# Adding half of an expert layer's outputs to x by per-token gates, in a kernel of eight transformer blocks on one core

## The diff under test

In q = 2, experts 0 to 15 stay in eight weighed units (S: spread and weigh, E: product); experts 16 to 31 go through eight direct units (D). A direct unit is four experts on two tiles of 128 tokens: for each tile one product with the tokens as stationary operand and the four experts' weights as 512 moving columns, into a PSUM slot with the tokens on the partitions; VectorE then adds each expert's 128 columns to x, times the token's gate as a scalar per partition. The gates of q = 2 are kept whole and multiplied once by the layer's tanh. All sixteen products of q = 2 stand ahead of the turn to q = 3 (before, the last three stood behind it), and the gating of q = 3 is cut in three pieces, two of them behind direct adds. q = 3 keeps its 16 weighed units.

```diff
@@ -249,11 +249,24 @@
 LEAD = 3
 
 
-def rest_units(q, part):
-
-    if q == 3:
-        return (range(0, 2), range(2, 3), range(3, 16 - BESIDE))[part]
-    return (range(0, 5), range(5, 10), range(10, 13))[part]
+MIXED0 = 8
+FIRST_UNITS = [
+    ["S0", "S1", "D0", "E0", "S2", "D1"],
+    ["E1", "S3", "D2", "E2", "S4", "D3", "E3"],
+    ["S5", "D4", "E4", "S6", "D5", "E5", "S7", "D6", "E6", "E7", "D7"],
+]
+
+
+def first_units(part):
+
+
+    for step in FIRST_UNITS[part]:
+        yield step[0], int(step[1:])
+
+
+def rest_units(part):
+
+    return (range(0, 2), range(2, 3), range(3, 16 - BESIDE))[part]
 
 
 def walk(head, tail, stats, turn, project, rest, finale):
@@ -358,6 +371,10 @@
     keys = [("a0", i) for i in range(4)]
     for q in range(12):
         n = {"attn": UNITS.get(q // 2), "moe0": 16, "lowrank": 2, "attn2": 1, "fp8": 0}[kind(q)]
+        if q == 2:
+            for part in range(3):
+                keys += [("d", n) if what == "D" else (2, n) for what, n in first_units(part) if what != "E"]
+            continue
         if q == 3:
             keys += [(3, i) for i in range(16 - BESIDE + LEAD)]
             for what, b, n in head_steps(4):
@@ -1121,15 +1138,26 @@
                               start=True, stop=True)
                 last.then_inc(s_full[S_USE[q, n][0]], 1)
 
+            def direct(n):
+
+                wait_s_free(pe, "d", n)
+                for c in range(2):
+                    tt, e = 2 * (n % 2) + c, 2 * MIXED0 + 4 * (n // 2)
+                    last = mm(slot("d", n)[:, 2 * c:2 * c + 2, :].rearrange("p g c -> p (g c)"),
+                              xnT[0][:, 128 * tt:128 * tt + 128],
+                              w_exp0[:, e:e + 4, :].rearrange("p e d -> p (e d)"), start=True, stop=True)
+                last.then_inc(s_full[S_USE["d", n][0]], 1)
+
             def expert_unit(q, n):
 
                 wait_s_read(pe, q, n)
                 if n == 0:
                     pe.wait_ge(o_free, O_USE[q, 0])
+                final = (MIXED0 if q == 2 else 16) - 1
                 for i in range(2):
-                    e = 2 * n + i
-                    last = mm(psO[:, :], w_exp0[:, e, :], weighed[n % 4][:, i, :], start=e == 0, stop=e == E0 - 1)
-                last.then_inc(o_full if n == 15 else mixed, 1)
+                    last = mm(psO[:, :], w_exp0[:, 2 * n + i, :], weighed[(n + MIXED0 * (q - 2)) % 4][:, i, :],
+                              start=n + i == 0, stop=n + i == final + 1)
+                last.then_inc(o_full if n == final else mixed, 1)
 
             def begin_experts(q):
                 turn_gates(q)
@@ -1137,8 +1165,9 @@
                     pe.wait_ge(loaded["sel0"], 16)
                     pe.wait_ge(loaded["w_exp0"], 16)
                 wait_t_read(pe, ("gates", q))
-                for n in range(LEAD):
-                    spread(q, n)
+                if q == 3:
+                    for n in range(LEAD):
+                        spread(q, n)
 
             def lowrank_unit(q, n):
                 wait_s_free(pe, q, n)
@@ -1272,12 +1301,19 @@
                         begin_experts(q)
                         pe.wait_ge(loaded["sq"], 16)
                         pe.wait_ge(loaded["rows"], 16)
-                    for n in rest_units(q, part):
+                    for what, n in first_units(part) if q == 2 else ():
+                        if what == "S":
+                            spread(q, n)
+                        elif what == "E":
+                            expert_unit(q, n)
+                        else:
+                            direct(n)
+                        if what != "S" and todo:
+                            prepare(todo.pop(0))
+                    for n in rest_units(part) if q == 3 else ():
                         expert_unit(q, n)
                         if n + LEAD < 16:
                             spread(q, n + LEAD)
-                        if todo:
-                            prepare(todo.pop(0))
                 elif k == "lowrank" and part == 0:
                     key = ("q1", q)
                     bank = begin_t(key)
@@ -1310,8 +1346,6 @@
                 if k == "attn":
                     run_steps(tail_steps(q))
                 elif k == "moe0":
-                    for n in range(13, 16) if q == 2 else ():
-                        expert_unit(q, n)
                     key = ("fin", q)
                     bank = begin_t(key)
                     pe.wait_ge(o_free, O_USE[q, 0] + 1)
@@ -1584,6 +1618,8 @@
                 xs = x[:, TILES * (q % 2):TILES * (q % 2) + TILES, :].rearrange("p t d -> p (t d)")
                 tick(v.scalar_tensor_tensor(xs, mixed3.rearrange("p m c -> p (m c)"),
                                             tg[:, X_SCALE[6]:X_SCALE[6] + 1], xs, ALU.mult, ALU.add))
+
+            gating3 = []
 
             def gating(q):
 
@@ -1636,28 +1672,51 @@
                 parts_of = (gate0_parts if first else gate_parts[:, q % 2]).rearrange("p t (i e) -> p t i e", i=3)
                 if q == 3:
                     wait_t_full(dve, ("gates", 2))
+                    settle()
                 for i in range(2):
                     link(v.tensor_copy(pb, g))
                     tick(v.tensor_copy(parts_of[:, :, i, :], pb))
-                    rest_of = parts_of[:, :, 2, :] if i == 1 else g
+                    rest_of = parts_of[:, :, 2, :] if i == 1 else hit[:, 1, :, 0:ne]
                     last = v.tensor_tensor(rest_of, g, pb, ALU.subtract)
                     if i == 0:
                         link(last)
+                        whole, g = g, hit[:, 1, :, 0:ne]
                 last.then_inc(gate_ready, 1)
                 dve.wait_ge(gate_ready, {2: 1, 3: 2, 14: 3, 15: 4}[q])
+                if q == 2:
+                    s = X_SCALE[1]
+                    link(v.tensor_scalar(whole, whole, tg[:, s:s + 1], None, ALU.mult))
 
             def weigh(q, n):
 
                 wait_s_full(dve, q, n)
-                if n >= 4:
-                    dve.wait_ge(mixed, 15 * (q - 2) + n - 3)
-                elif q == 3 and n == 3:
+                use = n + MIXED0 * (q - 2)
+                if use == MIXED0 + 3:
                     dve.wait_ge(o_full, O_USE[2, 0] + 1)
-                elif q == 3:
-                    dve.wait_ge(mixed, 13 + n)
+                elif use >= 4:
+                    dve.wait_ge(mixed, use - 3 if use < MIXED0 + 3 else use - 4)
                 src = slot(q, n).rearrange("p (i g) c -> p i (g c)", i=2)
-                v.tensor_tensor(weighed[n % 4], src, xnT[q % 2][:, :].unsqueeze(1).broadcast_to([128, 2, HT]),
+                v.tensor_tensor(weighed[use % 4], src, xnT[q % 2][:, :].unsqueeze(1).broadcast_to([128, 2, HT]),
                                 ALU.mult).then_inc(s_free[S_USE[q, n][0]], 1)
+
+            def add_direct(n):
+
+
+                wait_s_full(dve, "d", n)
+                settle()
+                for k in range(4):
+                    for c in range(2):
+                        tt, e = 2 * (n % 2) + c, 2 * MIXED0 + 4 * (n // 2) + k
+                        if k > 0:
+                            dve.wait_ge(dve_done, chain[0] - 1)
+                        last = v.scalar_tensor_tensor(x[:, tt, :],
+                                                      slot("d", n)[:, 2 * c + k // 2, 128 * (k % 2):128 * (k % 2) + 128],
+                                                      gate[:, 0, tt, e:e + 1], x[:, tt, :], ALU.mult, ALU.add)
+                        if (k, c) != (3, 1):
+                            tick(last)
+                last.then_inc(s_free[S_USE["d", n][0]], 1)
+                settle()
+                wait_s_read(dve, "d", n)
 
             def quantise(src, scale, tmp, dst, sig):
 
@@ -1712,9 +1771,12 @@
                         v.tensor_copy(parts[:, 1, :], left[:, :]).then_inc(done, 1)
                         dve.wait_ge(done, first + 2)
                         v.tensor_tensor(parts[:, 2, :], left[:, :], parts[:, 1, :], ALU.subtract).then_inc(done, 1)
-                elif k == "moe0":
+                elif q == 2:
                     for _ in gating(q):
                         pass
+                elif q == 3:
+                    gating3.append(gating(q))
+                    next(gating3[0])
 
             def head(q):
                 b, k = q % 2, kind(q)
@@ -1778,10 +1840,14 @@
                 elif k == "attn":
                     run_steps(rest_steps(q, part))
                 elif k == "moe0":
-                    if q == 2 and part == 0:
-                        for n in range(LEAD):
+                    for what, n in first_units(part) if q == 2 else ():
+                        if what == "S":
                             weigh(q, n)
-                    for n in rest_units(q, part):
+                        elif what == "D":
+                            add_direct(n)
+                            if n in (5, 6):
+                                next(gating3[0], None)
```

(1 more changed line is left out.)

## The computation

```python
def _L0_ffn_ref(x, router_w, expert_weights):
    logits = jnp.einsum('bsh,eh->bse', x, router_w)
    rw = jax.nn.softmax(logits, axis=-1).reshape(T, E)
    x_flat = x.reshape(T, H)
    vals, idx = jax.lax.top_k(rw, TOP_K)
    w_masked = jnp.zeros_like(rw).at[jnp.arange(T)[:, None], idx].set(vals)

    def body(acc, we):
        w_e, W_e = we
        return (acc + x_flat * w_e[:, None] @ W_e, None)
    out_flat, _ = jax.lax.scan(body, jnp.zeros((T, H), dtype=x.dtype), (w_masked.T, expert_weights))
    return out_flat.reshape(B, S, H)
...
x = x + jnp.tanh(g_xattn[0]) * _L0_xattn_ref(_layernorm(x, axis=-1), ctx_1024, ...)
x = x + jnp.tanh(g_ffn[0]) * _L0_ffn_ref(_layernorm(x, axis=-1), L0_ffn_router_w, L0_ffn_expert_weights)
x = x + jnp.tanh(g_xattn[1]) * _L1_xattn_ref(_layernorm(x, axis=-1), ctx_1024, ctx_1024, fside, mask, ...)
...
```

## Where the time went without the edit

| | |
|---|---|
| time, median of 3 runs | 543.05 us (540.75 to 545.61) |
| the profiled execution | 541.09 us, span 539.1 us |
| mean granted TensorE clock | 0.827 |
| PE busy | 413.3 us (77%) |
| DVE busy | 278.9 us (52%) |
| ACT busy | 204.9 us (38%) |
| chain that ended last, by engine | PE 58%, DVE 18%, ACT 11%, DMA 5%, issue 4%, POOL 3% |

### Its profile

How to read it: one execution, slowest core, us unless ns; L and a number is a source line. 1 busy time by engine, 2 the same in 40 slices (tenths; PEclk the granted TensorE clock), 3 DMA queues, 4 the chain that set the end, 5 groups by cost and what they waited for, 6 DMA issues and landing times.

```text
span 539.1 us, 5516 instructions
## 1 busy us (share of the span) xinstructions
PE 413.3 (77%) x1764; PEld 218.5 (41%) x1764; DVE 278.9 (52%) x676; ACT 204.9 (38%) x646; POOL 55.3 (10%) x52
## 2 busy tenths in 40 slices
PE   3968988799899954967489894861555888989996
PEld 3757866345444532534344333531221112233432
DVE  2354354635667957665641224436677453465443
ACT  1547651424110655888384232110110327424221
POOL 4024346201000000000000001000000000000000
PEclk9989989899999996868586677555575589989999
DMA  8960000022004333753000000000004000000000
GB/s 270 359 176 0 1 1 1 6 55 67 0 1 97 94 95 65 179 143 127 0 1 2 0 0 1 0 0 24 1 0 93 10 1 5 1 0 1 1 19 19
DMA packets 30646, 25.83 MB, mean 48 GB/s; under 512 B 2290, under 2 KB 28995, under 8 KB 30484
## 3 DMA queue, kind: packets, MB, share of 16 engines
q1 hardware_dynamic: 29000, 24.67, 16.5%
q10 hardware_dynamic: 1618, 0.82, 0.5%
HBM read 23.18 MB, written 2.19 MB: 47 GB/s over the span
## 4 chain that ended last, share of the span: by engine, by line
PE 58%; DVE 18%; ACT 11%; DMA 5%; issue 4%; POOL 3%; SPq 1%; DVEq 0%; ACTq 0%; POOLq 0%
PE psO L1131 8%; PE psS L1159 6%; ACT probs L1984 5%; PE psT L910 4%; PE psO L927 2%; PE psS L887 2%; DVE xn L1469 2%; POOL rstd L2221 2%; PE psT L1286 2%; DMA parts_scratch<-parts 2%; DVE negmax L1503 2%; PE psS L1119 2%; DVE negmax L1552 2%; ACT pT L1871 2%; DVE stats L1456 2%
## 5 line engine op out<-in xcount | busy, mean ns | idle before, releaser
L1984 ACT ACTIVATE probs<-scores_sb,negmax 128x154 f32<-128x154 f32 x136 | 61.7, 561 | 53.7 <-DVE negmax L1503 45.0
L1131 PE MATMUL psO<-pT,experts 128*128 128x512 f32 x128 | 62.0, 610 | 0.0
L1659 DVE TENSOR_TENSOR pT<-psS,xnT 128x1024 f32<-128x1024 f32 x32 | 38.6, 1221 | 28.1 <-PE psS L1119 25.0
L2221 POOL TENSOR_TENSOR rstd<-vareps,expo 128x4 f32<-128x4 f32 x16 | 16.1, 1007 | 354.1 <-DVE vareps L1461 354.1
L910 PE MATMUL psT<-const,probs 128*128 128x128 f32 x192 | 37.6, 328 | 4.7 <-ACT pT L1871 4.6
L1159 PE MATMUL psS<-xnT,experts 128*128 128x512 f32 x72 | 36.0, 623 | 0.2 <-DVE bias L1758 0.2
L910 PEld LDWEIGHTS psT<-const,probs 128*128 128x128 f32 x192 | 30.9, 213 | 7.8 <-ACT pT L1871 7.4
L904 PE MATMUL psM<-const,probs 128*104 128x128 f32 x48 | 15.5, 323 | 22.8 <-ACT pT L1871 17.5
L1984 ACT ACTIVATE probs<-psS,negmax 128x154 f32<-128x154 f32 x64 | 26.7, 551 | 16.5 <-DVE negmax L1503 16.5
L1552 DVE TENSOR_REDUCE negmax<-psS 128x4 f32<-128x616 f32 x32 | 24.1, 793 | 16.4 <-PE psS L1029 15.9
L1131 PEld LDWEIGHTS psO<-pT,experts 128*128 128x128 f32 x128 | 23.3, 192 | 19.9 <-issue 17.5
(11 more groups left out here) (265 smaller groups left out, 717.8 us busy)
## 6 DMA issues: line engine op xcount, KB each, us to landing
bias<-in_fside SPq DMA_DIRECT2D x8, 1232.0 KB, 6.8
early<-parts_scratch SPq DMA_DIRECT2D x21, 128.0 KB, 3.8
experts<-in_w_exp SPq DMA_DIRECT2D x1, 2048.0 KB, 11.3
parts_scratch<-parts SPq DMA_DIRECT2D x9, 128.0 KB, 1.7
sq<-in_sq SPq DMA_DIRECT2D x1, 704.0 KB, 12.6
phi<-in_phi SPq DMA_DIRECT2D x1, 616.0 KB, 11.5
experts<-in_w1T SPq DMA_DIRECT2D x1, 576.0 KB, 7.6
experts<-in_w3T SPq DMA_DIRECT2D x1, 576.0 KB, 6.9
```

Source lines behind the costliest of these rows:

```text
L1131: last = mm(psO[:, :], w_exp0[:, e, :], weighed[n % 4][:, i, :], start=e == 0, stop=e == E0 - 1)
L1659: v.tensor_tensor(weighed[n % 4], src, xnT[q % 2][:, :].unsqueeze(1).broadcast_to([128, 2, HT]), ALU.mult).then_inc(s_free[S_USE[q, n][0]], 1)
L1984: last = a(probs[:, ring, :, g], src[:, g, 0:SK], ACT.Exp, bias=negmax[:, ring, g:g + 1], accum_out=totals[:, g:g + 1])
L2221: g.tensor_tensor(rstd[:, :], vareps[:, :], expo[:, :], ALU.pow).then_inc(rstd_ready, 1)
```

## Timing with the edit

The edit cost 1.2% of the run time.

The changed kernel takes 548.55 us (median of 10 runs, 543.37 to 553.43), the kernel before 541.25 us (10 runs, 537.15 to 545.61): a ratio of 1.0118, 95% interval 1.0067 to 1.0168, so 1.2% slower, some 6.4 us. The ratio is of fast runs alone, without those in a slower state at a lower clock, and so smaller than the 7.3 us between the two medians. The forecast was 540.8 us, range 537.5 to 544.5, and the time lies above it. The profiled execution of the changed kernel took 547.77 us, its span 545.6 us against 539.1 us.

A forecast was written before the change was run, and what follows sets the result against it. TensorE was taken to bound the stage. Eight spreads save it 3.4 us, the added VectorE work hides, and about 2.2 us (0.4%) passes on, giving 540.8 us, range 537.5 to 544.5.

The forecast's parts named there:

- TensorE is the bound of the stage, and eight spreads of 0.43 us go: First half of the expert layer: TensorE sets the pace; eight spreads go, 3.4 us of its work.
- A direct add takes 2.2 us on VectorE and hides behind TensorE: Direct units: eight adds take 2.2 us a unit, adding 8 us to VectorE, which has 13 us idle.
- The split gating might break the adds and make VectorE the bound: Direct units: dependent adds take 4 us or more each unit, time about 549 us; over 1% slower has chance 0.07.
- The turning of the gates comes 1.6 us later, and the addition to x 2 to 2.5 us earlier: End of the first half: all sixteen products precede the turning, 1.6 us later; addition to x 2 to 2.5 us earlier.
- The gain of the stage passes on, about 2.2 us: Following layer: it starts from the addition to x, so about 2.2 us, 0.4%, passes on.

## Afterwards

### Why the prediction was wrong

The main cause of the slower time is one order of work that the forecast did not follow through ScalarE. With the gating of the second half cut in three, the subtraction that releases its exponentials came at 137.0 us, behind the sixth direct add. ScalarE stood 13.3 us at that exponential, with the copy of the projected keys behind it; TensorE's next preparation needed that copy's PSUM bank, waited 4.2 us from 133.97 us on, and then worked to 145 us at the lower clock (0.51 granted). With that one subtraction moved into the first piece, and nothing else changed, the kernel took 540.9 us, 0.9988 of the kernel before (0.9956 to 1.002), against 1.0118 for the change as made: the wait and the slow stretch behind it were gone. A second run that left ScalarE held just as long and only moved TensorE's blocked preparation behind the seventh weighed product gave 1.0025 (0.9981 to 1.0068), also without the wait.

The forecast was 2.2 us or 0.4% below a base of 543.05 us, the median of 3 runs; over 10 runs the kernel before took 541.25 us. So the forecast's number stood on a base 1.8 us too high; as a change, 0.4% faster was forecast and 1.2% slower measured.

Point by point:

- *TensorE is the bound of the stage, and eight spreads of 0.43 us go.* Right. With the subtraction moved, TensorE is busy all 33.30 us from 112 us to the turning of the gates, with which its work for the second half begins, at a clock of 1.00.
- *A direct add takes 2.2 us on VectorE and hides behind TensorE.* Right: 2.16 us in every unit, and VectorE waited for TensorE ahead of twelve of the sixteen units. Leaving out half of the adds gave a ratio of 1.0077 (1.0041 to 1.0114), not clearly less than the 1.0118 of the change as made, and the wait for the copy of the keys was still there, 3.1 us.
- *The split gating might break the adds and make VectorE the bound.* This was the forecast's way to a slower time, and it named the wrong engine. The cut left the adds at 2.16 us; put back in one piece, the gating ran ahead of the sixth weighing and TensorE waited 2.65 us for slots instead (544.26 us, 1.0057).
- *The turning of the gates comes 1.6 us later, and the addition to x 2 to 2.5 us earlier.* This is the step that failed: the sum took TensorE's list of work as gapless, looked only at VectorE's share of it, and put waits that come through ScalarE at nothing, without a reason. The turning came at 152.09 us, not at 143.7, and the addition at 157.94 us, 5.4 us later than before. Of the 7.5 us by which the turning comes later than with the subtraction moved (both counted from the layer norm of q = 3, the second half of the expert layer: 152.09 - 96.36 against 145.31 - 97.08), 4.2 are the wait; the remaining 3.3 fit the slower clock: the preparation took 2.5 us in place of 1.3, the product behind it 3.7 in place of 1.9 and a spread 0.85 in place of 0.43.
- *The gain of the stage passes on, about 2.2 us.* This step failed as well. With the subtraction moved, the stretch from the layer norm of q = 3 to that of q = 4 (the next attention) takes 56.08 us against 58.72 us, 2.6 us less, close to the 2 to 2.5 us of the sum. But from the layer norm of q = 3 to that of q = 6 (the feed-forward behind that attention) the same two kernels take 163.76 us and 163.48 us, so nothing of the gain is left there. Of what went, 0.8 us are in the second half of the expert layer (from the layer norm of q = 4 to that of q = 5) and 2.1 us in the attention behind it (from the layer norm of q = 5 to that of q = 6): 62.39 us in place of 60.27. The first stretches of that attention, before and with the subtraction moved:

```profile
199.10:210.00 10.90, 5.51 (x20) 3.29 (x20) 6.15 (x13) 5.05 (x20) 1.01 (x1) 0.69 0.01 2
210.00:220.00 10.00, 4.73 (x25) 2.74 (x25) 8.09 (x12) 6.73 (x28) 0.00 (x0) 0.66 0.82 162
```

```profile
198.50:209.40 10.90, 6.23 (x20) 3.82 (x20) 6.16 (x13) 5.06 (x20) 1.01 (x1) 0.60 0.01 2
209.40:219.40 10.00, 5.04 (x24) 2.73 (x24) 8.03 (x12) 6.79 (x28) 0.00 (x0) 0.50 0.84 164
```

The work is the same, and the granted clock is 0.60 and 0.50 where it was 0.69 and 0.66 before. That the 2.1 us go to the clock is read from single traces, and no run took it by itself; why the clock is lower there stays open.

The change as made loses a further 2.5 us in the second half of the expert layer: of it, 1.45 us are its last weighed product, at 3.18 us where it took 1.73 us, in a stretch with 0.88 of the clock granted where 1.00 was granted before. The rest of the 2.5 us wasn't taken apart. In part this comes back: the attention behind takes 58.89 us, 1.4 us less than before. The other traces fall in two groups. With half of the adds left out and with the gating in one piece, these two stretches take 46.90 and 46.95 us and then 58.91 and 58.90 us, much as in the change as made (47.02 and 58.89). With the subtraction moved and with the blocked preparation put later, they take 45.29 and 44.73 us and then 62.39 and 62.37 us. So what is won or lost ahead of this attention is in part undone in it, and here the gain of one stage could not simply be added to the total.

ScalarE's copy did not pass the waiting exponential: its input was there at about 128.7 us, and it ran at 137.56 us, 0.02 us after the exponential's end. The Trainium skill says in "Perfetto Trace Analysis", section Sequencer Loop, that an engine's sequencer reads the next instruction and pushes it into a queue, and that the instruction then waits for its semaphores. The trace agrees: the exponential waited 13.32 us for the one subtraction on VectorE that releases it.

### What to carry to other kernels

When one engine's work is cut into pieces and spread out, ask which piece releases other engines, and put that signal into the first piece; then follow what stands behind the waiting instruction on each of those engines, down to the buffer that the busiest engine needs next. A sum of busy times by engine cannot show such a loop: the bound here was full for 22 us and then stood still for 4 us, for one instruction of 0.27 us in the wrong place. And where a full TensorE is made to wait, the wait may not be the whole price: here 4.2 us of it brought 3.3 us more at the lower clock.

### What the runs showed of the hardware that was not expected

A TensorE wait can cost more than its length, and its length alone does not tell how much. Behind 4.2 us of wait the next 6.9 us ran at 0.51 of the clock and cost about 3.3 us more. With the gating in one piece, two waits of 1.19 and 1.46 us close to each other were followed by a direct product of 3.68 us in place of 1.88 us. At the turning of the gates waits of much the same size came out both ways: with the subtraction moved, waits of 0.68, 0.42 and 0.71 us were followed by a product of 3.26 us (0.64 granted from 148.9 to 153.7 us); with the gating in one piece, waits of 0.68, 0.69 and 0.71 us were followed by one of 1.88 us (1.00 granted from 145 to 157 us). What decides between the two, these runs do not show. The Trainium skill says in "TensorE: Matmul & The Clock Gate", Part 1, that the throttled state is the default and that activity releases it; the stretches of the change as made agree in that 6.9 us of work at 0.51 stand ahead of the return to 0.99, while 1.00 was still granted through the wait itself.

Dependent adds need not be dear: two chains of four adds of 128x128, interleaved with one always in flight, took 2.16 us for the eight, 0.27 us each.
